# First node stage of a two-layer graph network, dissolved into the sort of the edges by destination

## What was changed

The node work leaves its own stage. `x` is loaded as 25 pairs of blocks on 128 partitions, and normalised in the short block ahead of the sort; ScalarE does the squaring. The small weights are loaded in the front stage into unused columns of `x1_all`. Each of the first 25 turns of the sort's loop handles one pair: a transpose on TensorE at the start of the turn, the four products after the first group, copies on ScalarE, and two subtractions on VectorE after each group. The last turn of the sort stands unrolled without node work. The tables lie in a scratch area that the front stage uses before. `phase_nodes0` and its barrier are gone.

```diff
+def tables_load(sp, E, a, T):
+    full = E.N // P
+    sp.dma_start(T.x[:, 0:full], a["x"][0:full * P].rearrange("(b p) c -> p b c", p=P)).then_inc(T.s_x, 16)
+    sp.wait_ge(T.s_zero, 1)
+    sp.dma_start(T.x[0:E.N - full * P, full:full + 1],
+                 a["x"][full * P:E.N].rearrange("(b p) c -> p b c", b=1)).then_inc(T.s_x, 16)
+def tables_tensor_weights(nc, pe, E, T, psW):
+    I = E.ident[0:B, 0:B]
+    for k, w in enumerate((0, 1, 3)):
+        last = nc.tensor.matmul(psW[0:B, k * B:(k + 1) * B], E.bd[:, w], I, start=True, stop=True)
+    last.then_inc(T.s_w, 1)
+    pe.wait_ge(T.s_wc, 1)
+    nc.tensor.matmul(psW[0:B, 0:68], E.bd[:, 2], E.wM[:, :], start=True, stop=True).then_inc(T.s_q, 1)
+def tables_vector_weights(nc, dve, E, T, psW):
+    dve.wait_ge(T.s_w, 1)
+    nc.vector.tensor_copy(T.WKV[:, :], psW[0:B, 0:2 * B])
+    nc.vector.tensor_copy(E.wM[:, 0:B], psW[0:B, 2 * B:3 * B]).then_inc(T.s_wc, 1)
+    dve.wait_ge(T.s_q, 1)
+    nc.vector.tensor_scalar(T.WQ[:, :], psW[0:B, 0:68], 0.25, None, ALU.mult).then_inc(T.s_M, 1)
+def tables_vector_norm(nc, dve, E, T, link):
+    x, mean, r = T.x[:, 0:T.n], T.s[:, 0], T.s[:, 1]
+    sh = [P, T.n, B]
+    dve.wait_ge(T.s_x, 32)
+    link(nc.vector.tensor_reduce(mean, x, AXX, ALU.add))
+    link(nc.vector.tensor_scalar(mean, mean, 1.0 / B, None, ALU.mult))
+    nc.vector.tensor_tensor(x, x, bc(mean[:, :, None], sh), ALU.subtract).then_inc(T.s_var, 1)
+    dve.wait_ge(T.s_sq, 1)
+    link(nc.vector.tensor_reduce(r, T.sq[:, :, :], AXX, ALU.add))
+    nc.vector.tensor_scalar(r, r, 1.0 / B, 1e-5, ALU.mult, ALU.add).then_inc(T.s_var, 1)
+    dve.wait_ge(T.s_sd, 1)
+    link(nc.vector.reciprocal(r, r))
+    nc.vector.tensor_tensor(x, x, bc(r[:, :, None], sh), ALU.mult).then_inc(T.s_h, 1)
+def tables_scalar_norm(nc, act, T):
+    act.wait_ge(T.s_var, 1)
+    nc.scalar.activation(T.sq[:, :, :], T.x[:, 0:T.n], ACT.Square).then_inc(T.s_sq, 1)
+    act.wait_ge(T.s_var, 2)
+    nc.scalar.activation(T.s[:, 1], T.s[:, 1], ACT.Sqrt).then_inc(T.s_sd, 1)
+def tables_scalar_node(nc, T, pair):
+    nc.scalar.activation(T.hs[:, :], T.x[:, bass.ds(pair, 1), :], ACT.Relu).then_inc(T.s_hs, 1)
+def tables_tensor_turn(nc, pe, E, T, it):
+    pe.wait_ge(T.s_hs, it + 1)
+    pe.sem_inc(T.s_taken, 1)
+    nc.tensor.transpose(T.psT[0:B, 0:P], T.hs[:, :], E.ident[:, :]).then_inc(T.s_T, 1)
+def tables_scalar_turned(nc, act, E, T, it):
+    act.wait_ge(T.s_T, it + 1)
+    turned = T.psT[0:B, 0:P].rearrange("p (j c) -> p j c", j=2)
+    nc.scalar.activation(T.hT2[:, :, :, :], bc(turned[:, :, None, :], [B, 2, 2, B]), ACT.Copy).then_inc(T.s_hT, 1)
+    nc.scalar.activation(E.h0T[:, bass.ds(it * P, P)], T.psT[0:B, 0:P], ACT.Copy)
+def tables_tensor_products(nc, pe, T, it):
+    pe.wait_ge(T.s_hT, it + 1)
+    pe.wait_ge(T.s_rest, it + 1)
+    for j in (0, 1):
+        lhs = T.hT2[:, j].rearrange("p k c -> p (k c)")
+        nc.tensor.matmul(T.ps[:, j, 0:2 * B], lhs, T.WKV[:, :], start=True, stop=True)
+        last = nc.tensor.matmul(T.ps[:, j, 2 * B:], lhs, T.WQ[:, :], start=True, stop=True)
+    last.then_inc(T.s_tab, 1)
+def tables_scalar_first(nc, act, E, T, it):
+    act.wait_ge(T.s_tab, it + 1)
+    two = bass.ds(it * 2, 2)
+    nc.scalar.activation(E.kvA[:, two, :], T.ps[:, :, 0:2 * B], ACT.Copy)
+    nc.scalar.activation(E.qA[:, two, :], T.ps[:, :, 2 * B:], ACT.Copy).then_inc(T.s_t1, 1)
+def tables_vector_rest(nc, dve, E, T, it):
+    dve.wait_ge(T.s_t1, it + 1)
+    dve.wait_ge(T.s_third, it + 1)
+    two = bass.ds(it * 2, 2)
+    nc.vector.tensor_tensor(T.rest[:, :, 0:2 * B], T.ps[:, :, 0:2 * B], E.kvA[:, two, :], ALU.subtract)
+    nc.vector.tensor_tensor(T.rest[:, :, 2 * B:], T.ps[:, :, 2 * B:], E.qA[:, two, :], ALU.subtract).then_inc(T.s_rest, 1)
+def tables_scalar_second(nc, act, E, T, it):
+    act.wait_ge(T.s_rest, it + 2)
+    two = bass.ds(it * 2, 2)
+    nc.scalar.activation(T.t2[:, :, :], T.rest[0:B], ACT.Copy).then_inc(T.s_t2, 1)
+    nc.scalar.activation(E.kvA[B:P, two, :], T.rest[B:P, :, 0:2 * B], ACT.Copy)
+    nc.scalar.activation(E.qA[B:P, two, :], T.rest[B:P, :, 2 * B:], ACT.Copy).then_inc(T.s_t2, 1)
+def tables_vector_third(nc, dve, E, T, it):
+    dve.wait_ge(T.s_t2, it * 2 + 2)
+    two = bass.ds(it * 2, 2)
+    nc.vector.tensor_tensor(E.kvC[:, two, :], T.rest[0:B, :, 0:2 * B], T.t2[:, :, 0:2 * B], ALU.subtract)
+    nc.vector.tensor_tensor(E.qC[:, two, :], T.rest[0:B, :, 2 * B:], T.t2[:, :, 2 * B:], ALU.subtract).then_inc(T.s_third, 1)
...
+                n_bd = node_weights(sp, E, a, s_bd)
+                sp.wait_ge(s_bd, 16 * n_bd)
...
+                nc.vector.memset(E.wvl[:, :], 0.0)
+                nc.vector.memset(E.bd[:, :, :], 0.0)
+                nc.vector.memset(E.wM[:, :], 0.0)
...
-def phase_sort_dst(nc, E, sem):
+def phase_sort_dst(nc, E, a, sem):
     NT, NT0 = E.NT, E.NT0
     W = 2 * E.EF
@@ -2346,6 +2350,9 @@
         n = NT0 // (2 * GS)
         Q = (NT0 + 2 * GS) // 4
         keys = tmp("keysD", [P, 2, NT0 + 2 * GS], BF16)
+        HS = Hist(nc, tmp, pst, sem, "S", NT0)
+        T = Tables(nc, E, tmp, pst, sem, HS.psb)
+        s_norm = sem("t_norm")
         with ExitStack() as st2:
             flat = st2.enter_context(nc.sbuf_tensor("flatD", [Q, 4, P], BF16))
             psF = banks(nc, st2, "psFD", [P, 4 * P])
@@ -2353,23 +2360,33 @@
             with nc.Block() as block:
                 @block.sync
                 def _(sp):
+                    tables_load(sp, E, a, T)
                     sp.wait_ge(s_copied, 1)
                     sp.dma_start(E.line_edge.rearrange("o (c t) e -> t (o c) e", c=4), flat[:, :, :]).then_inc(s_lines, 16)
                     sp.wait_ge(s_lines, 16)
+                    sp.wait_ge(T.s_x, 32)
                 @block.tensor
                 def _(pe):
                     lines_tensor(nc, E, E.hi0, psF).then_inc(s_flat, 1)
+                    tables_tensor_weights(nc, pe, E, T, HS.psb)
+                @block.scalar
+                def _(act):
+                    tables_scalar_norm(nc, act, T)
                 @block.vector
                 def _(dve):
+                    link = Link(dve, s_norm)
+                    nc.vector.memset(T.x[:, E.N // P:], 0.0).then_inc(T.s_zero, 1)
+                    dve.wait_ge(s_flat, 1)
+                    nc.vector.tensor_copy(flat[:, :, :], psF[0:Q, :].rearrange("p (c e) -> p c e", c=4)).then_inc(s_copied, 1)
                     nc.vector.tensor_copy(keys[:, 0], E.hi0[:, :])
                     nc.vector.tensor_copy(keys[:, 1], E.lo0[:, :])
-                    dve.wait_ge(s_flat, 1)
-                    nc.vector.tensor_copy(flat[:, :, :], psF[0:Q, :].rearrange("p (c e) -> p c e", c=4)).then_inc(s_copied, 1)
+                    tables_vector_weights(nc, dve, E, T, HS.psb)
+                    tables_vector_norm(nc, dve, E, T, link)
         R = Rank(nc, tmp, pst, sem, "RD")
-        HS = Hist(nc, tmp, pst, sem, "S", NT0)
         s_hz = sem("s_hzS")
         pay = tmp("payD", [P, 2, GS, E.RD], F32)
         s_link, s_pay, s_taken = sem("s_linkD"), sem("s_payD"), sem("s_takenD")
@@ -2388,10 +2405,20 @@
                 rank_tensor_start(nc, pe, E, R, E.T0D[:, :])
                 pe.wait_ge(s_hz, 1)
                 histogram_open(nc, pe, HS)
-                with pe.Fori(0, n) as it:
+                def both(it, tables):
+                    if tables:
+                        tables_tensor_turn(nc, pe, E, T, it)
                     for par in (0, 1):
                         rank_tensor_group(nc, pe, E, R, it, par)
                         histogram_group(nc, pe, HS, it * 2 + par, par)
+                        if par == 0 and tables:
+                            tables_tensor_products(nc, pe, T, it)
+                with pe.Fori(0, T.n) as it:
+                    both(it, True)
+                for it in range(T.n, n):
+                    both(it, False)
                 histogram_close(nc, HS)
                 base_tensor(nc, pe, E, HS)
@@ -2400,7 +2427,11 @@
                 rank_scalar_start(nc, act, R)
                 rank_scalar_high(nc, act, R, 0, 2)
                 rank_scalar_same(nc, act, R, 1)
-                with act.Fori(0, n) as it:
+                tables_scalar_node(nc, T, 0)
+                def both(it, tables):
+                    if tables:
+                        tables_scalar_turned(nc, act, E, T, it)
                     for par in (0, 1):
                         rank_scalar_high(nc, act, R, 1 - par, nth(it, par, 3))
                         rank_scalar_same(nc, act, R, nth(it, par, 2))
@@ -2410,18 +2441,40 @@
                         nc.scalar.activation(pay[:, par, :, 2:E.RD],
                                              E.X[:, bass.ds(it * (2 * GS * W) + par * GS * W, GS * W)].rearrange(
                                                  "p (t c) -> p t c", c=W), ACT.Copy).then_inc(s_pay, 1)
+                        if tables and par == 0:
+                            tables_scalar_first(nc, act, E, T, it)
```

(107 more changed lines are left out.)

## What the kernel has to compute

```python
h = jnp.maximum(_layernorm(x, axis=-1), 0.0)         # x: 3125 nodes x 64
x = x + _L0_gnn_ref(h, edge_index, edge_attr_16, ...)  # 53125 edges
h = jnp.maximum(_layernorm(x, axis=-1), 0.0)
x = x + _L1_gnn_ref(h, src, dst, ...)

# in _L0_gnn_ref, what the change touches:
x = node_attr.reshape(N, H, DH)                      # 4 heads of 16
h_keys = jnp.einsum('nhd,hkd->nhk', x, Wk)
h_queries = jnp.einsum('nhd,hkd->nhk', x, Wq)
h_values = jnp.einsum('nhd,hvd->nhv', x, Wv)
keys_j = W_k[:, None, :] * h_keys[col] @ wkl_w + wkl_b
```

## Baseline

| | us |
|---|---|
| median of 3 runs | 3401.97 |
| profiled execution, own time | 3392.93 |
| its span in the trace | 3391.2 |
| front stage, to the last VectorE record of it | 0 to 192.5 |
| block that makes `keys` and `line_edge` | 197.96 to about 203 |
| sort by destination, first to last scatter issued | 221.7 to 783.9 |
| first node stage, first to last record | 792.5 to 900.0 |
| mean granted TensorE clock, share of full speed | 0.621 |

### One profiled run, no edit

How to read it: one execution, slowest core, us unless ns; L and a number is a source line. 1 busy time by engine, 2 the same in 40 slices (tenths; PEclk the granted TensorE clock), 3 DMA queues, 4 the chain that set the end, 5 groups by cost and what they waited for, 6 DMA issues and landing times. The chain is left out here.

```text
span 3391.2 us, 48745 instructions
## 1 busy us (share of the span) xinstructions
PE 2086.7 (62%) x13563; PEld 1417.4 (42%) x13564; DVE 1776.7 (52%) x3701; ACT 554.1 (16%) x1086; POOL 1401.6 (41%) x1373
## 2 busy tenths in 40 slices
PE   7645455543477676674664655266466364988997
PEld 3432223322444344342553633245355253875333
DVE  5655555554366665664886662522646465643001
ACT  4512221212311111111330002000000000012221
POOL 2037777771057777775000000077677772000000
PEclk9976666665555555555555965555555555569998
DMA  9941111110233333332550820155343234220000
GB/s 143 280 114 36 37 38 38 38 34 13 95 104 97 92 94 95 92 96 76 160 160 29 276 73 0 17 141 140 76 104 98 67 95 53 67 55 1 0 0 10
DMA packets 146347, 274.09 MB, mean 81 GB/s; under 512 B 51919, under 2 KB 58848, under 8 KB 146172
## 3 DMA queue, kind: packets, MB, share of 16 engines
q1 hardware_dynamic: 84828, 164.84, 17.0%
q0 software_dynamic: 52608, 91.35, 12.2%
q10 hardware_dynamic: 8864, 17.36, 1.4%
HBM read 180.08 MB, written 96.50 MB: 82 GB/s over the span
## 5 line engine op out<-in xcount | busy, mean ns | idle before, releaser
L1516 POOL DMA_INDIRECT y_g<-table,srcI x464 | 458.8, 989 | 392.2 <-POOLq L2501 221.7
L831 POOL DMA_INDIRECT by_src<-payS,RS_row x464 | 477.3, 1029 | 323.8 <-DVE payS L813 177.7
L2436 POOL DMA_INDIRECT by_dst<-payD,RD_row x416 | 431.2, 1037 | 178.6 <-issue 130.9
L1615 PE MATMUL y_ps<-rows,y_val 128*128 x1248 | 285.4, 420 | 61.0 <-DVE y_val L1748 49.5
L1615 PEld LDWEIGHTS y_ps<-rows,y_val 128*128 128x128 f32 x1248 | 272.0, 330 | 96.2 <-issue 96.2
L1748 DVE SCALAR_TENSOR_TENSOR y_val<-y_nodes,keyD,y_lg 128x128 f32 x624 | 171.7, 345 | 103.0 <-issue 102.9
L357 PE MATMUL S_hps<-S_hoh 128*64 128x64 bf16 x416 | 33.0, 244 | 278.3 <-DVE S_hoh L343 278.3
L1948 PE MATMUL d_ps<-d_hn,d_w1T 128*128 128x448 f32 x448 | 183.2, 555 | 17.8 <-ACT d_hn L1993 17.8
L1279 POOL MEMSET n_sel<- 68x64 f32 x1 | 0.1, 148 | 394.4 <-POOLq L1133 394.4
L772 PE MATMUL psKV<-kvA,ohDT 128*128 x464 | 67.6, 283 | 133.4 <-DVE payS L813 133.4
L191 PE MATMUL RS_psP<-RS_ohlo,RS_ohhi 128*128 128x512 f16 x472 | 121.1, 436 | 45.1 <-DVE RS_ohlo L178 45.1
(11 more groups left out here) (545 smaller groups left out, 4572.8 us busy)
## 6 DMA issues: line engine op xcount, KB each, us to landing
by_src<-unset POOLq DMA_DIRECT2D x8, 3770.0 KB
l_rows<-by_src SPq DMA_DIRECT2D x58, 520.0 KB
a_rows<-by_src SPq DMA_DIRECT2D x58, 520.0 KB, 4.5
rows<-by_dst_h SPq DMA_DIRECT2D x78, 292.0 KB
by_dst_h<-y_g ACTq DMA_DIRECT2D x58, 292.0 KB, 2.7
RS_line<-line_src SPq DMA_DIRECT2D x60, 256.0 KB, 3.3
lineD<-line_dst SPq DMA_DIRECT2D x60, 256.0 KB
y_line<-line_dst SPq DMA_DIRECT2D x60, 256.0 KB
```

The costliest lines, as they stand in the source:

```text
L831: nc.gpsimd.indirect_dma_start(out=E.ss_rows, out_offset=bass.IndirectOffsetOnAxis(ap=R.row[:, par, j:j + 1], axis=0), in_=pay[:, par, j, ...
L1516: nc.gpsimd.indirect_dma_start(out=g[:, par, j, :], out_offset=None, in_=E.table1, in_offset=bass.IndirectOffsetOnAxis(ap=E.srcI[:, i * GS ...
L1615: nc.tensor.matmul(psA[u][:, bass.ds(at[WIN + j], 1), 0:V], val[:, u, j], rows[:, u, bass.ds(at[j], 1), 0:V], start=False, stop=False)
L2436: nc.gpsimd.indirect_dma_start(out=E.sd_rows, out_offset=bass.IndirectOffsetOnAxis(ap=R.row[:, par, j:j + 1], axis=0), in_=pay[:, par, j, ...
```

## Measured

The kernel now needs 1.4% less time.

The changed kernel took 3350.02 us (median of 4 runs, 3347.2 to 3353.93), against 3401.62 us for the kernel before beside it (3393.5 to 3404.24). The ratio is 0.9861, with a 95% interval of 0.9848 to 0.9874: 1.4% faster, near the 3357 us forecast. Measured once more on another occasion the ratio was 0.988 (0.9859 to 0.9901).

What follows compares the result with a forecast made beforehand. The prediction took GpSimd's scatters and a serial loop with hardly more slack to bind the sort, with the node stage exposed behind it. -108 + 53 - 4 + 12 = -47 gave 3355 us, put at 3357; range 3336 to 3381.

Steps and rivals of the forecast that it cites:

- The node stage goes, 108 us: Behind the sort: the node stage stands alone with GpSimd empty, all on the path, and goes; -108 us.
- 2.1 us of TensorE time per turn land on the serial loop: Sort's loop: transpose about 0.4 us and products 1.7 us delay the next counts each turn; 25 turns cost 53 us.
- ScalarE's copies and VectorE's subtractions hide: Sort's loop: both fit into the engines' idle time while counts and base run; no term in the sum.
- GpSimd's lag goes, 4 us back: End of the sort: last scatter ended 14.9 us after its rows, about 11 suffice for eight; -4 us.
- Sort and lag together: Sort: the 53 us of TensorE work on the serial loop, less 4 us of GpSimd's lag.
- The block ahead grows by 12 us: Short block ahead of the sort: x arrives about 6 us after issue, five passes take about 1.7 us each; +12 us.
- Other stages stay: All remaining stages of the kernel: claimed unchanged, with no term in the sum.
- The strongest way to slower: Sort's loop: products, copies, subtractions run serially, about 4.5 us per turn, 112 us in all, about 3414 us; slower 0.03.
- The loop as the prediction tells it: Sort: serial loop of counts, ScalarE copy, six VectorE ranking operations, two one-hots, histogram; counts start every 10.81 us.
- The 2 us added to the sum for semaphore handling: Whole kernel: likeliest time put at 3357 us, a little above the sum's 3355 us, for semaphore handling.

## Review

### Why the prediction was right

The time fell because the node stage of 108 us, in which GpSimd was empty, went, while its work costs the sort only 49 us and the block ahead of the sort 11 us. The mechanism was the one forecast; that the size came out this near (3350.0 us against 3357) is partly luck, since two terms of the sum were off in opposite directions, and what was left out is small (4 us and less). The work that was dissolved into the sort is cheap there because all of it except TensorE's part fits into idle time, to within 0.2 us per turn; TensorE's part stands on the serial loop and is paid in full. Two measurements show it. With the four products moved from behind the histogram into TensorE's idle gap ahead of it, and nothing else changed, the kernel took 3306.39 us where the changed kernel beside it took 3351.87 us, and the sort 567 us where it took 611. With the same 25 turns in a loop of their own behind the sort, the kernel took 3479.0 us, against 3416.29 us for the kernel before beside it: it is the overlap that gains, not 128 partitions or the pairing of blocks.

- The node stage goes, 108 us. Measured 107.8 us (792.5 to 900.3), all of it on the path: the first load of the sort by source now starts 8.7 us after the end of the last scatter, as the node stage did before.
- 2.1 us of TensorE time per turn land on the serial loop, 53 us in 25 turns. The turn grew from 21.50 to 23.66 us, and from the first rows to the last the sort took 548.2 us before and 601.3 us after (L301 at 220.63 and 768.84 us, and at 231.24 and 832.56 us): 53.1 us. The parts were off and by luck cancelled: the products 1.90 us instead of 1.7, since 0.2 us more than the pace of two blocks pass before the counts start, and the transpose 0.21 us instead of 0.4. That 0.4 had no row behind it; the transpose's own record is 0.41 us long, but the counts start 0.20 us after it does (647.80 and 648.00 us). Computing the products twice cost another 32 us, 1.38 us per turn in the trace. The Trainium skill, page "TensorE: Matmul & The Clock Gate", section "Part 3: Packing small matmuls", says that matmuls start and end strictly in program order; the trace agrees, with the counts at 660.74 us, 0.46 us after the last product began, and no record of them before it.
- ScalarE's copies and VectorE's subtractions hide. They do, nearly or wholly: with the products in the gap and all copies and subtractions still in the sort, it took 567.1 us against 561.7 us in the kernel before, which is 5.4 us in 25 turns, or 0.22 us each. That is near the transpose's 0.21 us; but GpSimd, which waited for no rows in either kernel, also had scatters 5.5 us longer in all (437.3 against 431.8 us), and no run separates the two.
- GpSimd's lag goes, 4 us back. The last scatter ended 14.9 us after its rows were ready before and 11.0 us after (832.73 to 843.73): 3.9 us. The lag has its origin in three pauses of GpSimd in the sort, 1.9, 1.7 and 1.7 us instead of 0.3 us; before the change its stream never made them up, and in the changed kernel, where it waits 1.4 us for rows in most turns, it does. With the products in the gap the last scatter ends 14.8 us after its rows again. Sort and lag together: +49 forecast, +49.3 us measured (561.2 to 610.5).
- The block ahead grows by 12 us. It grew by 10.8 us (5.3 to 16.1), and begins 1.5 us earlier; the first scatter then comes 1.3 us later after it than before. x arrived 5.8 us after its issue, and VectorE's four passes took 1.82 or 1.83 us each; the squaring on ScalarE took 1.54 us.
- Other stages stay. Not quite: the sort by source, which reads the tables, took 4 us longer in two pairs of traces of the kernels before and after (627.3 to 631.0, and 627.1 to 631.1). This term was put at nothing without a reason. Its cause is not settled: GpSimd's scatters in that stage took 5 us longer together (477.3 and 482.3 us), the granted clock of the stage was 0.52 before and 0.50 after, and the register operation ahead of each look-up took 46 ns before and 55 ns after; none of these was isolated by a run. It does not depend on where the node work stands in the sort.
- The strongest way to slower, a chain of products, copies and subtractions one after another on the loop, which would have made 3414 us: it did not come. The subtractions end at 662.30 us, 1 us before the copy of the next sums starts at 663.31 us, and that copy is released by TensorE:

```profile
662.01 0.29 DVE L649 TENSOR_TENSOR t_rest<-t_ps,scratch 128x136 f32<-128x136 f32 x1
...
663.31 0.60 ACT L252 ACTIVATE RD_tab<-RD_psP 128x512 f16<-128x512 f32 x1 [1.80 <-PE RD_psP L197]
```

- The loop as the prediction tells it has six VectorE operations of ranking. The trace of the kernel before shows ten per group (645.14 to 650.74 us), from the subtraction at L265 to the rows at L301. The sum does not use their number.

Up to the sort by source the forecast was -47 us and the traces show -107.8 + 49.3 + 10.8 - 1.5 + 1.3 = -47.9 us. At the end the traces are 42.6 us apart and the medians 51.6 us, because the profiled execution of the kernel before was 8.7 us faster than its median. The 2 us added to the sum for semaphore handling have no row behind them, and no run shows them.

### What to carry to other kernels

When side work is dissolved into a loop, price each engine's share by where it stands between two hand-overs of that loop, not by that engine's busy share: here ScalarE's and VectorE's part cost at most 0.2 us per turn, while 2.1 us of TensorE, which waits over 5 us twice per turn, cost 2.1 us. In this loop TensorE ran what stood ahead of its long wait for nothing and what stood behind it at full price; moving four matmuls across one wait was worth 45 us, nearly as much as the whole change. The gain ends where the next stream has no slack: behind it GpSimd waited for nothing more. A side loop that is mostly hand-over (6 us per turn here, with TensorE busy for 2.4) cost 150 us alone and under 50 us inside the sort.

### What the runs showed of the hardware

- The same products took 1.9 us behind the histogram and about 1.1 us in the gap, and so were little more than half as long, besides being off the loop. The windows view of just these stretches (busy time and records of TensorE, its weight loads, VectorE, ScalarE and GpSimd, then the granted clock) gives the two levels of the clock: 0.50 (1.2 GHz) behind the histogram, in the changed kernel, after TensorE had waited 5.8 us; 1.00 (2.4 GHz) in the gap, right behind the matmuls of the ranking.

```profile
658.80:660.70 1.90, 1.90 (x10) 1.78 (x8) 0.00 (x0) 0.00 (x0) 1.29 (x3) 0.50 0.04 9
```

```profile
642.10:643.20 1.10, 1.10 (x12) 0.97 (x9) 1.03 (x1) 0.85 (x1) 0.80 (x2) 1.00 0.07 16
```

- VectorE's conversion of 128x8 numbers took 0.40 us beside GpSimd's scatters and 0.17 us while GpSimd waited; scatters in turn lasted 0.97 us mostly and up to 2.01 us where VectorE wrote its one-hots. The Trainium skill, page "SBUF — State Buffer", section "Who interferes with whom", says that the two engines share one pair of ports, held exclusively; the runs agree that both get longer, but do not show the port itself.
- GpSimd pauses three times in its 416 scatters for longer than the usual 0.30 us: before scatters 113, 225 and 337, counted from zero, 112 apart. The pauses are 1.90, 1.72 and 1.73 us in the kernel before (the first shown below), and stand at the same scatters in the changed kernel and in the one with the products in the gap. Their cause is not known.

```profile
375.19 0.97 POOL L2436 DMA_INDIRECT by_dst<-payD,RD_row  x1 [1.90 <-issue]
```

- Two streams of one pace: before the change the serial loop took 10.75 us per group and GpSimd 10.8 us for eight scatters with their pauses. GpSimd waited for rows only once, ahead of the first, and its lag behind them stayed within 0.1 us from group to group except at the three pauses, so GpSimd had no slack to make them up. The trace does not tell which of the two holds the other. With the products in the gap they run so again.
